# Rows of a mixture of experts, brought to the experts' tiles by an inverse order in place of a scatter

### What does this kernel compute?

```python
h = layernorm(x + o, g1, b1)
probs = jax.nn.softmax(h @ wg, axis=-1)
topv, topi = jax.lax.top_k(probs, K)                 # K = 2
topv = topv / topv.sum(-1, keepdims=True)
w = (topv[..., None] * jax.nn.one_hot(topi, E, dtype=h.dtype)).sum(-2)
h1 = jax.nn.gelu(jnp.einsum('bsd,edf->ebsf', h, w1) + bb1[:, None, None, :])
y = jnp.einsum('ebsf,efd->ebsd', h1, w2) + bb2[:, None, None, :]
moe = jnp.einsum('ebsd,bse->bsd', y, w)
return layernorm(h + moe, g2, b2)
```

### Which lines change?

The scatter stage and `sorted_rows`, with its zero fill, are gone. `route` computes for each of the 40 x 256 places which token stands there: every pair's place is taken apart into a group of 128 places and a lane in it, both are spread into one-hot rows, and 64 float16 matmuls add up token numbers (less 2048, and added back at the end) into `ps_source`. `experts` gathers the rows of h by that list, two indirect DMAs a tile, on GpSimd. Places of padding hold row 2048. The splits of w1 lie in `after_attentions`, one per chunk; those of w2 lie in `route`, with the subtraction on GpSimd.

```diff
+    stage = t.sbuf("af_w", [P, 2, CC, F])
+    w_in, w_high, w_low = [t.sem(f"af_w_in{k}") for k in range(2)], t.sem("af_w_high"), t.sem("af_w_low")
+    w1t = w1.rearrange("e (c p) f -> e p c f", p=P)
...
+            def load_w(e):
+                if e < E:
+                    if e >= 2:
+                        sp.wait_ge(w_low, e - 1)
+                    sp.dma_start(stage[:, e % 2], w1t[e]).then_inc(w_in[e % 2], 16)
...
+            load_w(0)
+            load_w(1)
...
+                load_w(c + 2)
...
+                dve.wait_ge(w_high, c + 1)
+                nc.vector.tensor_tensor(w1s[1][:, c], stage[:, c % 2], w1s[0][:, c], ALU.subtract).then_inc(w_low, 1)
...
+                act.wait_ge(w_in[c % 2], 16 * (c // 2 + 1))
+                nc.scalar.copy(w1s[0][:, c], stage[:, c % 2]).then_inc(w_high, 1)
...
-def route(nc, t, cst, logits, weight, place, tile_expert):
-
-
-
+def route(nc, t, cst, logits, weight, place, tile_expert, source, w2, w2s, bb_dram, bb):
...
+    FC = F // P
+    SUBTILES = TILES * R // P
+    PART = 8
+    PARTS = 2 * TT // PART
...
+        @block.sync
+        def _(sp):
+            for e in range(E):
+                if e >= 2:
+                    sp.wait_ge(w_low, e - 1)
+                sp.dma_start(stage[:, e % 2], w2t[e]).then_inc(w_in[e % 2], 16)
+            for k in range(2):
+                sp.dma_start(bb[k][:, :, :], bb_dram[k]).then_inc(bb_in[k], 16)
+            for k in range(2):
+                sp.wait_ge(bb_in[k], 16)
...
+                act.wait_ge(w_in[e % 2], 16 * (e // 2 + 1))
+                nc.scalar.copy(w2s[0][:, e], stage[:, e % 2]).then_inc(w_high, 1)
+
+        @block.gpsimd
+        def _(pool):
+            for e in range(E):
+                pool.wait_ge(w_high, e + 1)
+                nc.gpsimd.tensor_tensor(w2s[1][:, e], stage[:, e % 2], w2s[0][:, e], ALU.subtract).then_inc(w_low, 1)
...
+            for part in range(PARTS):
+                pe.wait_ge(split_up, part + 1)
+                for i in range(PART):
+                    n = part * PART + i
+                    last = nc.tensor.matmul(ps_source[:, :], lanes[:, part % 2, i, :], subtiles[:, part % 2, i, :],
+                                            start=(n == 0), stop=(n == 2 * TT - 1))
+                last.then_inc(inverted, 1)
...
+            link(nc.vector.tensor_copy(place_i[:, :, :], placef[:, :, :]))
+            link(nc.vector.tensor_single_scalar(subtile_i[:, :, :], place_i[:, :, :], P.bit_length() - 1, ALU.logical_shift_right))
+            link(nc.vector.tensor_copy(subtile[:, :, :], subtile_i[:, :, :]))
+            link(nc.vector.scalar_tensor_tensor(out=lane[:, :, :], in0=subtile[:, :, :], scalar=-float(P), in1=placef[:, :, :],
+                                                op0=ALU.mult, op1=ALU.add))
+            lane_numbers = const(cst, "lane")
+            for part in range(PARTS):
+                if part >= 2:
+                    dve.wait_ge(inverted, part - 1)
+                first = part * PART // 2
+                for s in range(2):
+                    nc.vector.tensor_tensor(lanes[:, part % 2, s * PART // 2:(s + 1) * PART // 2],
+                                            lane[:, first:first + PART // 2, s].unsqueeze(2).to_broadcast([P, PART // 2, P]),
+                                            lane_numbers.unsqueeze(1).to_broadcast([P, PART // 2, P]), ALU.is_equal)
+                for i in range(PART):
+                    s, k = divmod(i, PART // 2)
+                    last = nc.vector.tensor_scalar(subtiles[:, part % 2, i], lane_numbers[:, 0:SUBTILES], subtile[:, first + k, s:s + 1],
+                                                   const(cst, "token")[:, first + k:first + k + 1], ALU.is_equal, ALU.mult)
+                last.then_inc(split_up, 1)
...
-def scatter_and_split(nc, t, h, place, xs, w1, w2, w1s, w2s, bb_dram, bb):
...
+            dve.wait_ge(inverted, PARTS)
+            link(nc.vector.tensor_scalar(sourcef[:, :], ps_source[:, :], float(MIDDLE), None, ALU.add))
+            nc.vector.tensor_copy(source[:, :], sourcef[:, :])
+
+
+def experts(nc, t, cst, h, source, ys, tile_expert, bb, w1s, w2s):
...
-            for par in range(2):
-                sp.dma_start(xc[:, par], xst[par]).then_inc(x_in[par], 16)
-
-            def load(k, par):
-
-                sp.wait_ge(turned, 2 * k + par + 1)
-                sp.dma_start(xc[:, par], row(xst[bass.ds(2 * (k + 1) + par, 1)])).then_inc(x_in[par], 16)
-
             def store(k, par):
                 sp.wait_ge(y_used, 2 * k + par + 1)
                 sp.dma_start(row(yst[bass.ds(2 * k + par, 1)]), yc[:, par]).then_inc(y_left[par], 16)
 
-            for par in range(2):
-                load(0, par)
-            with sp.Fori(1, PAIRS - 1) as k:
-                for par in range(2):
-                    load(k, par)
-                    store(k - 1, par)
-            for k in range(PAIRS - 2, PAIRS):
+            with sp.Fori(0, PAIRS) as k:
                 for par in range(2):
                     store(k, par)
             for par in range(2):
                 sp.wait_ge(y_left[par], 16 * PAIRS)
 
+        @block.gpsimd
+        def _(pool):
+
+            for i in range(TILES):
+                if i >= 2:
+                    pool.wait_ge(turned, i - 1)
+                for s in range(SUB):
+                    nc.gpsimd.indirect_dma_start(xc[:, i % 2, s, :], None, h_rows,
+                                                 bass.IndirectOffsetOnAxis(source[:, SUB * i + s:SUB * i + s + 1], 0)).then_inc(x_in[i % 2], 16)
+
         @block.tensor
         def _(pe):
             def turn(k, par, first):
                 i = 2 * k + par
-                pe.wait_ge(x_in[par], 16 * (k + 1))
+                pe.wait_ge(x_in[par], 16 * SUB * (k + 1))
...
-                if xs is not None and g < FILLS:
-                    pool.dma_start(xs.rearrange("(n p r) c -> n p (r c)", n=FILLS, p=P)[g], zeros[:, :]).then_inc(filled, 16)
-            if xs is not None:
-                pool.wait_ge(filled, 16 * FILLS)
```

### Where does the old version spend its time?

How to read it: one execution, slowest core, us unless ns; L and a number is a source line. 1 busy time by engine, 2 the same in 40 slices (tenths; PEclk the granted TensorE clock), 3 DMA queues, 4 the chain that set the end, 5 groups by cost and what they waited for, 6 DMA issues and landing times. The chain is left out here.

```text
span 2394.3 us, 38078 instructions
## 1 busy us (share of the span) xinstructions
PE 1970.7 (82%) x12152; PEld 1322.3 (55%) x12153; DVE 1440.5 (60%) x4093; ACT 1081.8 (45%) x2386; POOL 481.6 (20%) x533
## 2 busy tenths in 40 slices
PE   5989399999999879439999999978203999999944
PEld 3444155555555456225555555537202999899833
DVE  3887378787777245137787877726533444444436
ACT  0222046666666623105666666665232333333344
POOL 0453211111111144011111111110183000000063
PEclk8999589999999989758999999999556999999977
DMA  3556745455553056574555644215384111111165
GB/s 118 205 192 217 173 104 106 106 120 125 123 114 77 12 191 220 178 159 122 151 146 149 168 123 119 75 35 168 102 284 163 50 47 49 48 48 48 35 196 160
DMA packets 229213, 300.87 MB, mean 126 GB/s; under 512 B 90272, under 2 KB 170144, under 8 KB 227536
## 3 DMA queue, kind: packets, MB, share of 16 engines
q1 hardware_dynamic: 218704, 265.38, 40.0%
q0 software_dynamic: 8064, 27.47, 3.3%
q10 hardware_dynamic: 2304, 6.29, 1.2%
HBM read 184.55 MB, written 113.25 MB: 124 GB/s over the span
## 5 line engine op out<-in xcount | busy, mean ns | idle before, releaser
L1899 ACT ACTIVATE a_p<-a_st 128x512 f32<-128x512 f32 (+3 forms) x1536 | 680.8, 495 | 403.9 <-PE a_st L1934 389.3
L1828 DVE CUSTOM_DVE_ANT_0 a_kept<-a_r,mask 128x128 f32<-128x128 f32 (+3 forms) x1024 | 455.3, 485 | 152.8 <-PE a_r L1916 152.7
L1916 PE MATMUL a_r<-a_k,a_q 96*128 96x512 f32 (+3 forms) x1536 | 454.5, 374 | 107.5 <-DMA a_k<-k_high 99.0
L1934 PE MATMUL a_st<-a_q,a_k 98*128 98x512 f32 (+3 forms) x1536 | 527.1, 384 | 17.8 <-DMA a_q<-a_mrow 6.2
L1934 PEld LDWEIGHTS a_st<-a_q,a_k 98*128 98x128 f32 x1536 | 283.5, 190 | 238.8 <-ACT a_p L1899 176.0
L1916 PEld LDWEIGHTS a_r<-a_k,a_q 96*128 96x128 f32 x1536 | 292.6, 200 | 187.2 <-DMA a_k<-k_high 99.8
L1831 DVE TENSOR_REDUCE a_mx<-a_r 128x1 f32<-128x512 f32 x512 | 329.3, 685 | 84.6 <-PE a_r L1916 80.4
L1810 POOL TENSOR_SCALAR_AFFINE_SELECT a_p<-a_p 128x512 f32<-128x512 f32 x256 | 163.1, 637 | 949.7 <-ACT a_p L1899 949.7
L1953 PE MATMUL a_o<-a_p,a_v 128*32 128x512 f32 (+3 forms) x3072 | 338.8, 514 | 0.0
L1358 ACT ACTIVATE ex_gelu<-ex_h,bb 128x256 f32<-128x256 f32 x320 | 125.5, 476 | 125.8 <-PE ex_h L1300 125.8
L1300 PE MATMUL ex_h<-ex_xh,w_high 128*128 128x256 f16 x640 | 175.6, 274 | 0.2 <-ACT ex_gelu L1358 0.2
(11 more groups left out here) (182 smaller groups left out, 2339.4 us busy)
## 6 DMA issues: line engine op xcount, KB each, us to landing
a_q<-q_high SPq DMA_DIRECT2D x240, 128.0 KB, 3.4
a_k<-k_high SPq DMA_DIRECT2D x240, 128.0 KB, 3.5
sw<-w_dram SPq DMA_DIRECT2D x16, 1024.0 KB
a_k<-k_low SPq DMA_DIRECT2D x120, 128.0 KB, 3.7
a_q<-q_low SPq DMA_DIRECT2D x120, 128.0 KB, 3.7
sorted_rows<-a_zeros POOLq DMA_DIRECT2D x8, 1280.0 KB, 6.5
ex_xc<-sorted_rows SPq DMA_DIRECT2D x40, 256.0 KB, 2.7
expert_rows<-ex_yc SPq DMA_DIRECT2D x40, 256.0 KB, 2.2
```

The costliest lines, as they stand in the source:

```text
L1828: nc.vector.tensor_tensor_reduce(kept[:, n % BANKS, 0:width], scores, mask[:, 512 - width:512], 1.0, 3 * MASKED, ALU.add, ALU.max, best).t ...
L1899: nc.scalar.activation(prob[:, h, u % KEPT, 0:width], ps_st[s % 3][:, 0:width], ACT.Exp, scale=scale / copies).then_inc(p_ready, 1)
L1916: return nc.tensor.matmul(ps[e][:, 0:width], part_of(0, g, h, 0, depth)[:, qt * P:(qt + 1) * P], part_of(1, g, h, 0, depth)[:, k0 * P:k0 * ...
L1934: nc.tensor.matmul(ps_st[s % 3][:, 0:width], part_of(1, g, h, 0, depth + 2)[:, j * P:(j + 1) * P], part_of(0, g, h, 0, depth + 2)[:, q0:q0 ...
```

### What were the times without the change?

| | |
|---|---|
| median of 3 runs | 2399.0 us (2398.29 to 2403.82) |
| profiled execution, its time and its span | 2396.01 us, 2394.3 us |
| busy, whole span: TensorE, VectorE, ScalarE, GpSimd | 1970.7, 1440.5, 1081.8, 481.6 us |
| 1606 to 1685 us (most of `after_attentions`): TensorE, VectorE, ScalarE busy | 60.25, 44.61, 34.19 us; DMA share 0.48, 155 GB/s |
| 1706 to 1840 us (end of `route`, all of `scatter_and_split`): the same, and GpSimd | 5.61, 47.80, 31.53, 83.28 us; DMA share 0.69, 233 GB/s |
| 1890 to 2260 us (`experts`): TensorE busy | 370.00 of 370 us |

### Faster or slower?

Run time went down by 2.6%.

| | before | after |
|---|---|---|
| median, same chip | 2399.33 us (2398.29 to 2403.82, 4 runs) | 2332.95 us (2329.3 to 2341.14, 4 runs) |
| ratio, with its 95% interval | | 0.9741 (0.9719 to 0.9763) |
| span of the profiled execution | 2394.3 us | 2327.6 us |
| first load behind the second attention to first MAX8 | 86.9 us | 87.5 us |
| first MAX8 to first turning of the experts' rows | 137.4 us | 79.4 us |

The kernel is 66 us faster. The two traces differ by 66.7 us: 58.0 us in the stretch from router to first tile, and 9.2 us ahead of all changed stages. `after_attentions` with w1's splits in it is 0.6 us longer, and the experts and `combine` take what they took.

What follows compares the result with a forecast made beforehand. No engine is full where the change acts; the scatter stage, within 137.4 us of TensorE standing still, lies on the path that sets the end. Sum: 2399 - 73 + 6 = 2332 us, range 2314 to 2353.

Steps and rivals of the forecast that it cites:

- w1's splits: In the stage before the router: 1.9 us on ScalarE and 2.3 us on VectorE each, mostly in gaps; 6 us given back.
- The stretch behind the router: First MAX8 to first turning: 64 us in place of 137, 73 us less.
- That worst case: Upper end of the range: a stage of 75 us behind the router, against 45 us at best.
- The router's own chain plus the inverse: VectorE behind the router: chain 20 us plus inverse some 21 us, 42 us in all, shorter than w2's splits beside it.
- w2's splits: Beside the router's chain: eight splits, subtraction on GpSimd, 54 us for all, some 57 us with block ends.
- its cycle of 13.6 us per two experts: w2's splits with two buffers: load up to 7.8 us, cast 1.9 us, GpSimd subtraction about 4.7 us.
- The 64 small one-hot operations: Part of the inverse on VectorE: estimated 0.15 us each, twice what each of the 32 MAX8 took.
- The first gathers: Before TensorE starts: two issues of 1.3 us and 4 us of landing, about 7 us, in place of 3 for plain load.
- The dropped zero fill: Removing the zero fill of the scatter's tensor was taken as worth nothing.
- Gathers that come late in every tile: In the experts: issue and landing late by 3.5 us in each of 40 tiles would cost 140 us, giving 2472 us.

### Why was the prediction right in its sum and wrong in three of its terms?

The forecast was 2332 us with a range of 2314 to 2353, and the kernel took 2332.95 us. The direction and the main mechanism held: the scatter stage lay wholly on the path, and what replaced it is shorter. But that the sum hit the middle is luck, as errors cancelled: it took 73 us off the stretch from router to experts and added 6 us in front, where the trace shows 58.0 us off, 0.6 us added, and 9.2 us that no term had. The stretch behind the router, forecast at 64 us and at 75 at worst, took 79.4 us. (That worst case makes 2343 us by the forecast's own terms, so the last 10 us up to the bound of 2353 come from no term.)

**The main cause of the gain.** TensorE had no expert's tile to work on for 137.4 us behind the router's first operation; with the change it is 79.4 us, because a scatter that had to be complete became a gather that only has to be one tile ahead. The larger part is the gather itself: with the gather and the inverse order alone, and the weights split in a block of their own, this stretch was 102.0 us, 35.4 us less, and the kernel took 2349.36 us against 2395.2 on its chip. With the weights moved and the scatter kept the stretch was 145.7 us and the time 2396.46 us against 2395.2: no gain. (Both kernels have the wider constants, of which more below.) The scatter needs 64 indirect writes issued by GpSimd ahead of the first tile, one every 1.27 us (80 us even with nothing beside them); the gather needs 80, but only the first two are in front of TensorE, and of the others TensorE waited for the second tile's alone. Once no scatter is there, the weights are the longest thing left, and hiding them in the stages in front pays: 102.0 to 79.4 us.

**The router's own chain plus the inverse were forecast at 42 us, hidden under w2's splits of 54: wrong, the two terms were in the wrong order.** w2's splits took 51 us (1688.85 to 1739.84). That is close to the forecast, though its cycle of 13.6 us per two experts doesn't follow from its terms (7.8, 1.9 and 4.7 us make 14.4); it measured 11.2 us, as most loads landed in 5.1 us and a subtraction took 4.06. VectorE's chain took 74.3 us and set the block. Two things had been mis-sized. The 64 small one-hot operations took 0.24 us each (1.94 us for eight) where 0.15 was taken; the chain with nothing in its way (measured with the weights in a block of their own) was 46.5 us. The larger: 27.8 us in which VectorE stood still because GpSimd's subtractions ran beside it. The proof is the kernel that leaves out GpSimd's subtractions and has ScalarE write w2's low part as a second cast, with the loads and the first casts in place: the stretch was 51.7 us in place of 79.4, and the time 2300.58 us. The prediction had moved an elementwise operation to an idle engine and counted the two engines as independent. The Trainium skill (SBUF — State Buffer, section "Who interferes with whom") says that VectorE and GpSimd share one pair of SBUF ports; VectorE wants it for a copy, cast or tensor_scalar in a two-port mode, and for an operation with two SBUF inputs when GpSimd's reads SBUF; whichever is issued second waits for the other's whole instruction. The trace agrees: beside subtractions of 4.06 us, a copy of 16 columns took 3.91 us and ended 0.03 us behind the subtraction's end, and a one-column addition of two SBUF inputs took 4.04 us, while a copy out of PSUM (0.43 us) and a reduction (0.69 us) under a running subtraction were not held.

**The first gathers were to be issued and land in about 7 us: right in kind, 5.1 us.** That is from the source list's end at 1763.14 to the first turning at 1768.26 us; the landing, estimated at 4 us, was 3.1 us in the median of the gathers.

**w1's splits were to cost 6 us in the stage in front: wrong, 0.6 us.** The stage went from 86.9 to 87.5 us while it moved 245 GB/s in place of 155. What failed is the step from added bytes to added time; the DMA share was 0.48 before and 0.70 after, so there was room, and VectorE had gaps: ahead of one step of the normalisation it had waited 17.1 us and now waited 2.1, while the eight subtractions took 18.3 us. In the kernel with both weights in one block the DMA engines moved 357 GB/s at a share of 0.96, which shows how much room there had been.

**The dropped zero fill was taken as worth nothing: right.** With the fill put back the ratio to the kernel before was 0.9715 (0.9698 to 0.9732), and 0.9741 without (0.9719 to 0.9763).

**Not seen at all: 9.2 us ahead of the changed stages.** The change makes the constants tile 120 columns wider. With that alone in the kernel before, the time was 2389.36 us beside 2396.68 (ratio 0.9958, 0.9928 to 0.9987), and the first MAX8 came 10.8 us earlier. So the wider tile is the likely cause of most of these 9 us, but the interval leaves 3 to 17 us to it, and the 9.2 us are one trace against one. The first load behind the second attention came 4.4 to 10.5 us earlier in the six kernels with the wide tile than in the one trace without it. How the tile acts stays open.

**Gathers that come late in every tile were named as the way to a slower kernel.** They did not come late: 311.5 us of GpSimd's time in `experts` it waited for TensorE, and TensorE lost nothing from the third tile on.

### What carries over to other kernels?

Ask of a reordering stage which side has to be complete before the consumer starts: a scatter must be whole, a gather only has to be ahead by one tile, and an inverse order from one-hot matmuls (here 27 us of VectorE, undisturbed) can be cheaper than the difference. Before work is moved from a busy engine to an idle GpSimd, look for what VectorE does beside it: here each 4 us subtraction held up a VectorE chain of 0.2 us steps, and the chain paid 27.8 us. And a sum that comes out right is no proof of its terms; compare stretch by stretch.

### What did the runs show of the hardware that was not expected?

- Eight VectorE operations (copies, a cast, a shift, two-input additions and one-hot rows, all from SBUF to SBUF) stood still until a running GpSimd `TENSOR_TENSOR` of 4.06 us had ended, 27.8 us in all; with GpSimd idle the same operations took 0.16 to 0.32 us. A reduction from SBUF to SBUF (0.69 us) was not held.
- GpSimd subtracted 2048 elements a partition in 4.09 us in the mean, less than twice the 2.35 us of its addition of 1024, and VectorE did the same subtraction in 2.28 us.
- One indirect DMA of 128 rows of 1 KB cost GpSimd 0.95 us, and the next began 0.30 us later; with the weights loaded and split beside it, a scatter's took 1.30 us in the mean.
- The 16 DMA engines moved 357 GB/s in 50 us of plain 1 MB loads.
- A constants tile wider by 120 columns, with no other change, made the kernel before 7.3 us faster in the median (ratio 0.9958, 0.9928 to 0.9987); by which way is open.
